# Row maxima of two key chunks taken as s1 + relu(s0 − s1) in a two-layer transformer kernel

## The chip, the cores and the metric

The kernel is written in Bass for one Trainium2 chip and runs on all 8 cores as one program. Every core computes the whole of layer 0 and, of layer 1, its own 256 of the 2048 tokens. The metric is device microseconds of the slowest core. Engines are called by their names in the profile: PE (TensorE, matrix products), DVE (VectorE), ACT (ScalarE), POOL (GpSimd), SP (SyncE, which issues most DMAs).

## The reference

Cut to what matters here, layer 0's attention, with B = 1, S = 2048, 16 heads of D = 8:

```python
scores = jnp.einsum('bthd,bshd->bhts', q, k * softmax_scale)
scores = scores + causal_mask                 # upper triangle -10000
attention = jax.nn.softmax(scores, axis=-1)
context = jnp.einsum('bhts,bshd->bthd', attention, v)
x = x + context @ Wout + bout + ffn(xn)       # ffn: 128 -> 512 -> 128 with ternary weights
```

Layer 1 (a linear attention, a causal softmax attention and a mixture of experts) follows and is not touched.

## The kernel before

**Tiles.** A softmax needs the largest score of each row. The kernel computes the scores twice: once with queries on the partitions, to reduce each row to its maximum along the keys, and once with keys on the partitions, to take exponentials and multiply them with the values. Queries and keys come in 4 chunks of 512 (`CH`); each float32 number is split into three bf16 parts, so that a head of 8 dimensions takes 48 rows, and two halves of the heads lie on partitions 0 and 64. Maxima and exponentials go by 16 jobs: a query chunk `cq` in the order 3, 2, 1, 0 (`ORDER`) and 4 heads `j`. Job 0 to 3 belong to chunk 3 and see four key chunks each; jobs 4 to 7 belong to chunk 2 and see three.

**A maximum unit** ("max" in `unit`) is one product of 128 queries of one head with up to 512 keys on PE (L863; on the diagonal chunk also two products with a mask, L873) into a PSUM bank, and one reduction of the bank to a column of `part_max` on DVE (L1062). Three banks (`slots`) rotate: the PE takes a bank again when the DVE has reduced the unit three before. A full key chunk is 16 such units of 128x512 for a job (4 query tiles, 2 head pairs, 2 halves). When a job's units are done, the DVE joins the chunks' columns, negates and splits them in two bf16 parts (L1070, L1081, L1083), the PE turns them (L879, "turn"), the DVE copies them out (L1087) and SP writes them into two rows of the query tile `qs` (L836), so that the second score product has the maximum already subtracted.

**Exponentials.** `scores` (L922) puts one 128x512 score tile into one of four banks (`SRING`), and ACT takes its exponential into `probs` (L991). Four tiles make a group; `product` (L944) multiplies the group with the values. `probs` has four places (`RING`). On the diagonal POOL clears a corner of the group first (L1025). The last group of a job is followed by a copy of the result on ACT (L1012), products on PE (L884) and a division on DVE (L1091, L1093). The feed-forward network shares the four banks: 16 "up" entries (PE L955, relu on ACT L1001, square on POOL) and 16 "down" entries (PE L961, copy on ACT L1006).

**Order.** Each engine's queue is in order. A planner (`Plan`, a beam search over a small cost model, run when the kernel is built) decides in which order units, scores, products and network entries stand; all engines' queues follow that one list. A unit of a job may stand any number of jobs ahead of that job's exponentials.

**Front.** `layer0_front` projects queries and keys, splits them (`PROJECTED` gives the order of the eight chunks), writes the parts to DRAM and reads them back in rows of 48 (`write_parts` L94, `stage_parts` L102, both on SP's queue). Three late query chunks are split between maximum units (`split_late`).

Of the kernel before, what the change touches and what calls it, by code (L numbers as in the profile page):

```python
# [13 lines left out]
P = 128  # L14
# [3 lines left out]
H, D = 16, 8  # L18
# [3 lines left out]
CH = 512  # L22
NC = S // CH
TC = CH // P
# [10 lines left out]
OT = OWN // P  # L35
# [69 lines left out]
def layer0_front(core, ps, c, x_chunks, first_weights, others, weights, qs, ks, rows_of, ones, wqkv, bias, bias_v, bout, w_fc,  # L105
                 w_proj, fbT, v, x, xn, cols, tern, m1, values, parts, parts_dram, q_staged, k_staged):
# [9 lines left out]
    LATE = PROJECTED.index((1, TOKENS[-1])) + 1  # L116
    st, mv = core.sb("n0_st", [P, T, 6]), core.sb("n0_mv", [P, T, 2])
# [16 lines left out]
        core.sem(f"p0_{n}") for n in ("mm", "moved", "high", "rested", "middle", "v_ready", "v_moved", "kb", "split"))  # L134
    stored = [core.sem(f"p0_stored{u}") for u in range(U)]
# [15 lines left out]
    def sync(sp):  # L151
# [21 lines left out]

        for u in range(LATE):
            write(u)
            if u:
                stage(u - 1)
        stage(LATE - 1)
        for u in range(LATE, U):
            write(u)  # L180
            stage(u)
        sp.wait_ge(ones_placed, 32)

    def scalar(act):
# [35 lines left out]
        middle_of(NC)  # L220
        for u in range(LATE, U):
            parts_of(u)
# [54 lines left out]
    def vector(dve):  # L277
# [51 lines left out]
        for u in range(2, LATE):  # L329
            subtract_high(dve, u)  # L330
            value_unit(u - 2)
            subtract_middle(dve, u)
        dve.wait_ge(small, 1)
        dve.tensor_copy(m1[:], ps[0:RANK, 6, 0:P]).then_inc(m1_moved, 1)
        value_unit(NC - 1)
        dve.wait_ge(v_moved, NC)
# [63 lines left out]
    return programs, tern_made, biased, late, [(sem, STORED) for sem in stored]  # L400
# [16 lines left out]
class State:  # L417
    __slots__ = ("mode", "issue", "half", "act", "dve", "pool", "slots", "banks", "first", "scored", "weighed", "taken",
                 "special", "ready", "moved", "exped", "clear", "turned", "squared", "turns", "used", "before", "event", "entry")

    def copy(self):
# [6 lines left out]
        other.used, other.before, other.event, other.entry = self.used, self.before, self.event, self.entry  # L428
        return other
# [43 lines left out]
class Plan:  # L473
# [6 lines left out]
    def __init__(self, width, order, units_of, groups_of, arrives, others=(), network=(), slots=(3, 1), search=(40, 500, 1.0)):  # L480
# [7 lines left out]
        self.units_of, self.groups_of = units_of, groups_of  # L488
# [3 lines left out]
        self.maxima = [(n, unit) for n, (cq, j) in enumerate(self.jobs) for unit in units_of[cq]]  # L492
        self.last_max_of = {n: f for f, (n, _) in enumerate(self.maxima)}
        self.total = (0, 0, 0)
# [3 lines left out]
    def first_state(self):  # L498
# [8 lines left out]
        state.turns, state.used, state.before, state.event, state.entry = frozenset(), (0, 0, 0), None, None, None  # L507
        return state

    def operands(self, n, unit):  # L510
        return max(self.arrives["q", self.jobs[n][0]], self.arrives["k", unit[2]])
# [9 lines left out]
    def choices(self, state):  # L521
# [5 lines left out]
        if state.first < len(self.maxima):  # L527
            n, unit = self.maxima[state.first]
            if self.last_max_of[n] != state.first or n < 2 or n - 2 in state.turns:
                at.append((max(in_rows, state.slots[0], self.operands(n, unit)), "max"))  # L530
        if state.scored < len(self.groups) * self.SB:
# [18 lines left out]
    def unit(self, state, kind, n, what=None):  # L550
        if kind == "max":
            prs, i, kc, w, masked, halves = what
# [5 lines left out]
            last = self.last_max_of[n] == state.first  # L558
            seen = state.reduced(end, len(halves) * w * len(prs), Clock.MAXIMA if last else 0)
            if last:  # L560
                state.special += ((seen, "turn", n),)
# [16 lines left out]
        state.event, state.entry = "unit", (kind, n, what)  # L578

# [38 lines left out]
    def step(self, before, what):  # L618
# [8 lines left out]
        elif what == "scores":  # L627
            self.scores(state)
        elif what == "product":
# [15 lines left out]
    def best(self, width, patience, spread):  # L645
        beam, done = [self.first_state()], None
        while beam:
            ahead = {}
            for state in beam:
# [7 lines left out]
                for when, what in at:  # L657
                    if when <= soon + patience:
                        further = self.step(state, what)
                        key = (further.first, further.scored, further.weighed, *further.taken, len(further.special))  # L660
# [6 lines left out]
    def collect(self, state):  # L667
# [6 lines left out]
        for event, entry in reversed(steps):  # L674
# [3 lines left out]
            elif event == "network":  # L678
                self.events.append((event, len(self.ring)))
                self.ring.append(entry)  # L680
            elif event == "scores":
# [10 lines left out]
        self.at = {entry: b for b, entry in enumerate(self.ring)}  # L692
        self.network_turned = {kind: u for u, (kind, n, _) in enumerate(self.units) if kind in ("fc", "lora", "pr")}
# [5 lines left out]
TOKENS = (3, 0, 1, 2)  # L699
PROJECTED = ((0, 3), (1, 3), (1, 0), (1, 1), (1, 2), (0, 2), (0, 1), (0, 0))  # L700

EVERY = Plan(CH, ORDER,
             [[(prs, i, kc, P * (i + 1) if kc == cq else CH, P * i if kc == cq else None, (half,))
               for kc in (cq, *range(cq)) for i in range(TC)
               for prs in (((0, 1),) if kc == cq and 2 * P * (i + 1) <= CH else ((0,), (1,))) for half in range(2)] for cq in range(NC)],
             [[(t, max(0, t - TC * cq) * P, P if t >= TC * cq else 0) for t in range(TC * (cq + 1))] for cq in range(NC)],
             {("q", 3): 0, ("k", 3): 3000, ("k", 0): 9000, ("k", 1): 15000, ("k", 2): 21000,
# [5 lines left out]
                [[((pr,), i, kc, CH, 0 if kc >= 2 * i else None, (0, 1))  # L713
                  for kc in ORDER for i in reversed(range(OT)) if kc < 2 * (i + 1) for pr in range(2)]],
                [[(t, t * OK, OK) for t in range(T)]],
                {("q", 0): 0, ("k", 3): 0, ("k", 2): 0, ("k", 1): 0, ("k", 0): 3000},
# [22 lines left out]
def attention(nc, core, ps, tag, plan, c, qs, ks, values, masks, wo, base, out, q_staged, k_staged, probs, probs_free=(),  # L739
              more_loads=None, loads_after=None, before=None, base_ready=None, network=None, others=None, aside=None, roots=None, between=None):  # L740
# [80 lines left out]
    with nc.Block() as block:  # L821
# [20 lines left out]
        def _(pe):  # L842
            q_here, k_here = set(), set()
            if before:
                before["tensor"](pe)

# [1125 lines left out]
```

## Time and profile before

| | us |
|---|---|
| median of 3 runs | 671.03 |
| lowest, highest run | 668.19, 721.16 |
| profiled execution, its slowest core (core 0) from first to last instruction | 664.2 |
| the same on the other cores | 657.4 to 663.4 |

The profile is one execution, so the shares and durations below are of the 664.2 us. What the runs measure beyond it, 671.03 − 664.2 = 6.8 us, lies around the span and is not in the trace. In a profile's rows a product on PE is pipelined and its end is modelled, so a PE that reads as busy may still have room.

### The profile page before, as it was taken

What the parts mean: (1) busy time and instruction counts of PE and PEld (TensorE: products, weight loads), DVE (VectorE), ACT (ScalarE), POOL (GpSimd) and SP (SyncE); (2) the same over time, 40 slices, a digit from 0 to 9 for tenths busy, and PEclk for the clock granted to TensorE, in tenths of its full rate; (3) what the DMA queues carried; (4) which work ended last, traced back from release to release, by engine and by line L of the source; (5) the groups of instructions that cost most, each with busy time, mean ns of one, the idle gap of its engine ahead of it and who ended that gap; (6) DMA issues with size and microseconds to landing.
All of it is one profiled execution on the core that took longest, in us unless ns stands there. A gap on an engine that the chain in (4) does not pass through costs nothing. (4 is left out here: it accounts for less than half of the span.)

```text
span 664.2 us, 12962 instructions; the slowest of 8 cores (657.4 to 664.2 us)
## 1 busy us (share of the span) xinstructions
PE 592.1 (89%) x4978; PEld 273.0 (41%) x4978; DVE 524.8 (79%) x1068; ACT 399.0 (60%) x911; POOL 122.1 (18%) x167
## 2 busy tenths in 40 slices
PE   3779899999999999999999999998795678998598
PEld 1433353232423242323333343443464224664497
DVE  4877888999999989998999989885486688771344
ACT  2511128888786978797888878784134125656242
POOL 3683330120101010101001111144243100000000
PEclk9967787999999899998999999995699759997699
DMA  5895530000000000000001200000049801141000
GB/s 137 228 244 136 127 58 1 1 2 1 2 1 2 1 2 2 1 1 2 2 1 29 102 2 1 2 3 0 6 97 244 188 1 35 65 143 51 1 1 9
DMA packets 35542, 32.13 MB, mean 48 GB/s; under 512 B 7156, under 2 KB 33924, under 8 KB 35220
## 3 DMA queue, kind: packets, MB, share of 16 engines
q1 hardware_dynamic: 31288, 23.95, 15.1%
q10 hardware_dynamic: 4192, 7.34, 3.5%
q8 instruction: 40, 0.66, 0.4%
q14 instruction: 22, 0.18, 0.1%
HBM read 21.17 MB, written 9.96 MB: 47 GB/s over the span
## 5 line engine op out<-in xcount | busy, mean ns | idle before, releaser
L1062 DVE TENSOR_REDUCE a_part_max<-psum 128x1 f32<-128x512 f32 (+5 forms) x624 | 396.3, 698 | 39.6 <-PE psum L873 22.3
L991 ACT ACTIVATE a_probs<-psum 128x512 f32<-128x512 f32 (+8 forms) x768 | 331.8, 529 | 120.8 <-PE psum L922 69.0
L863 PE MATMUL psum<-ks,queries 48*128 48x512 bf16 (+3 forms) x736 | 197.8, 381 | 20.2 <-DVE a_part_max L1062 11.4
L922 PE MATMUL psum<-queries,ks 50*128 50x512 bf16 (+15 forms) x896 | 178.3, 327 | 5.8 <-DMA queries<-a_max_rows 3.5
L944 PE MATMUL psum<-a_probs,values 128*9 128x512 f32 (+15 forms) x1792 | 178.0, 486 | 4.6 <-POOL a_probs L1025 2.9
L863 PEld LDWEIGHTS psum<-ks,queries 48*128 48x128 bf16 x736 | 52.8, 95 | 172.0 <-DVE a_part_max L1062 146.0
L922 PEld LDWEIGHTS psum<-queries,ks 50*128 50x128 bf16 x896 | 57.0, 96 | 74.2 <-ACT a_probs L991 43.0
L1025 POOL TENSOR_SCALAR_AFFINE_SELECT a_probs<-a_probs 128x512 f32<-128x512 f32 x64 | 40.8, 639 | 219.6 <-ACT a_probs L991 219.4
L944 PEld LDWEIGHTS psum<-a_probs,values 128*9 128x9 f32 x1792 | 30.0, 90 | 48.6 <-issue 27.4
L873 PE MATMUL psum<-future,rows 64*128 64x128 bf16 (+2 forms) x384 | 45.8, 223 | 0.0
L873 PEld LDWEIGHTS psum<-future,rows 64*128 64x128 bf16 x384 | 32.0, 99 | 12.3 <-issue 2.5
L1001 ACT ACTIVATE hidden<-psum 128x512 f32<-128x512 f32 x16 | 9.8, 610 | 26.7 <-PE psum L955 26.7
L1044 POOL TENSOR_TENSOR x<-a_down_out,x 128x128 f32<-128x128 f32 x16 | 7.8, 490 | 89.6 <-ACT a_down_out L1006 89.6
L1038 POOL TENSOR_TENSOR hidden<-hidden 128x512 f32<-128x512 f32 x16 | 16.7, 1043 | 35.3 <-ACT hidden L1001 35.3
L884 PE MATMUL psum<-ident,a_ctx_rows 128*128 128x36 f32 x144 | 21.0, 294 | 1.8 <-ACT a_ctx_rows L1012 1.8
L884 PEld LDWEIGHTS psum<-ident,a_ctx_rows 128*128 128x128 f32 x144 | 19.7, 211 | 6.6 <-issue 4.4
L961 PE MATMUL psum<-projT,hidden 128*128 128x128 f32 x128 | 22.0, 324 | 0.0
L1692 ACT ACTIVATE moe_silu<-psum 128x256 f32<-128x256 f32 x24 | 9.0, 384 | 21.4 <-PE psum L1673 15.6
L955 PE MATMUL psum<-cols,fcT 128*128 128x512 f32 x32 | 21.8, 769 | 0.0
L961 PEld LDWEIGHTS psum<-projT,hidden 128*128 128x128 f32 x128 | 18.7, 224 | 4.9 <-issue 2.2
L1006 ACT COPY a_down_out<-psum 128x128 f32<-128x128 f32 x16 | 4.4, 273 | 27.0 <-PE psum L961 26.9
L1732 DVE TENSOR_TENSOR moe_hidden<-psum,moe_silu 128x256 f32<-128x256 f32 x24 | 10.0, 424 | 11.8 <-ACT moe_silu L1692 11.7
(201 smaller groups left out, 506.3 us busy)
## 6 DMA issues: line engine op xcount, KB each, us to landing
ks<-parts SPq DMA_DIRECT2D x16, 384.0 KB, 7.2
parts<-a_probs SPq DMA_DIRECT2D x8, 384.0 KB, 3.2
queries<-parts SPq DMA_DIRECT2D x8, 384.0 KB, 6.2
parts<-a_probs SPq DMA_DIRECT2D x8, 256.0 KB, 3.7
queries<-in_tables ACTq DMA_DIRECT2D x1, 2048.0 KB, 7.6
parts<-parts SPq DMA_DIRECT2D x4, 384.0 KB, 4.4
gates<-in_wg ACTq DMA_DIRECT2D x1, 1536.0 KB, 6.8
ups<-in_wu ACTq DMA_DIRECT2D x1, 1536.0 KB, 7.8
```

The costliest lines, as they stand in the source:

```text
L863: ins = pe.matmul(ps[:, bank + b, m * w:(m + 1) * w], qs[rows(half, False), cq, 2 * j + pr, i * P:(i + 1) * P], ks[rows(half, False), 2 * ...
L873: ins = pe.matmul(ps[:, bank + b, 0:len(prs) * w].rearrange("p (m w) -> p m w", w=w)[:, :, masked + after:], c["rows64"][these, part], hid ...
L884: ins = pe.matmul(ps[:, bank, i * HR:(i + 1) * HR], ctx_rows[:, n % 2, i * P:(i + 1) * P], heads_of_rows, start=True, stop=True)
L922: ins = pe.matmul(bank[:, m, skip:W], ks[rows(half, True), 2 * j + pr, t * P:(t + 1) * P], qs[rows(half, True), cq, 2 * j + pr, skip:W], s ...
L944: ins = pe.matmul(ps[32 * g:32 * g + D + 1, O0, skip:W], values[:, t, HQ * j + g, :], probs[:, k % RING, g % 2, g // 2, skip:W], start=(t ...
L955: ins = pe.matmul(ps[:, bank_of(b), :], fcT[:, what * P:(what + 1) * P], cols[:, n * CH:(n + 1) * CH], start=True, stop=True)
L961: ins = pe.matmul(ps[:, bank_of(b), 0:P], relu[:, g, what * P:(what + 1) * P], projT[:, g, :], start=(g == 0), stop=(g == G - 1))
L991: act.activation(probs[:, k % RING, half, prs[0]:prs[-1] + 1, skip:W], ps[:, bank_of(b), :].rearrange("p (h q) -> p h q", h=HB)[:, :, skip:W],
L1025: pool.affine_select(out=corner, in_=corner, compare_op=ALU.is_ge, fill=0.0, base=0, pattern=[[0, 2], [0, 2], [1, masked]], channel_multip ...
L1038: pool.tensor_tensor(relu[:, g, :], relu[:, g, :], relu[:, g, :], ALU.mult).then_inc(squared, 1)
L1062: dve.tensor_reduce(part_max[live, b, :, kc].rearrange("p (h m i) -> p h m i", h=2, m=2)[:, halves[0]:halves[-1] + 1, prs[0]:prs[-1] + 1, ...
L1732: dve.tensor_tensor(hidden[:, u % (2 * HC), :], ps[:, u % G, OWN:], silu[:, u % G, :], ALU.mult).then_inc(mixed, 1)
```

## The change

Of the jobs of query chunks 3 and 2, key chunks 0 and 1 lie wholly in the past. For these the maximum over both chunks is now taken at once: max(s0, s1) = s1 + relu(s0 − s1). In place of the 16 units of chunk 0 and the 16 of chunk 1, a job has 16 "lifted" units: a product with the difference of the two key chunks (L940) into one of the four banks of the exponentials, its relu on ACT into one of 4 tiles of 128x512 (L1098, `LIFTS`), the product with chunk 1 as before into a maximum bank, and on DVE one instruction that adds the two and reduces the sum to its maximum (L1173). The difference of the keys is taken and split in the front, written to DRAM and staged like a key chunk ("gap", into `norms.hid`, which is free until layer 1's norms). The key chunks are projected in the order 3, 2, 0, 1 instead of 3, 0, 1, 2. The planner has a new kind of entry, "lift", in the ring of the exponentials.

```diff
+GAP = (0, 1)
+LIFTS = 4
+LIFTED = (4, 4, 4, 4, 4, 4, 4, 4)
+def lifted(n, i, kc):
+    return n < len(LIFTED) and i < LIFTED[n] and kc in GAP
...
-TOKENS = (3, 0, 1, 2)
-PROJECTED = ((0, 3), (1, 3), (1, 0), (1, 1), (1, 2), (0, 2), (0, 1), (0, 0))
+TOKENS = (3, 2, 0, 1)
+PROJECTED = ((0, 3), (1, 3), (1, 2), (1, 0), (1, 1), (0, 2), (0, 1), (0, 0))
...
+            for kc in (cq, *reversed(range(cq))) for i in range(TC) if not (lifted(n, i, kc) and kc == GAP[0])
...
 # sync of the front
+        write_gap()
         stage(LATE - 1)
+        stage_gap()
+        stage(first_keys)
...
 # scalar of the front
+        act.wait_ge(gap_made, 1)
+        act.copy(gap_parts[:, 0, :], gap_flat).then_inc(gap_high, 1)
         for u in range(LATE, U):
+            if u == LATE + 1:
+                act.wait_ge(gap_rested, 1)
+                act.copy(gap_parts[:, 1, :], gap_rest).then_inc(gap_middle, 1)
             parts_of(u)
...
 # vector of the front: three subtractions of 128x512 (gap_flat, gap_rest, gap_parts)
...
 # tensor
+                pe.matmul(ps[:, bank_of(b), 0:w], qs[rows(halves[0], False), cq, 2 * j + prs[0], i * P:(i + 1) * P],
+                          gap["keys"][rows(halves[0], False), 2 * j + prs[0], 0:w], start=True, stop=True,
+                          skip_group_check=True).then_inc(scored, 1)
...
 # scalar
+                elif kind == "lift":
+                    m = plan.ring[e][1]
+                    act.wait_ge(scored, e + 1)
+                    if m >= LIFTS:
+                        act.wait_ge(unit_used, plan.lift_units[m - LIFTS] + 1)
+                    act.activation(gap["lifted"][:, m % LIFTS, :], ps[:, bank_of(e), :], ACT.Relu).then_inc(exped, 1)
...
 # vector
+                    if lifted:
+                        m = plan.lift_units.index(u)
+                        dve.wait_ge(exped, plan.at["lift", m, None] + 1)
+                        raised = gap["lifted"][:, m % LIFTS, :]
+                        dve.tensor_tensor_reduce(out=raised, in0=ps[:, bank, :], in1=raised, scale=1.0, scalar=FLOOR, op0=ALU.add, op1=ALU.max,
+                                                 accum_out=part_max[:, b, row:row + 1, kc]).then_inc(unit_used, 1)
```

On DVE, the end of job 0's maxima and the start of job 1's; in the queue before, with L1062 the reductions and L1087 the copy that releases the first exponentials:

```order
L1062 TENSOR_REDUCE a_part_max<-psum 128x1 x20
L1070 TENSOR_REDUCE a_neg_max<-a_part_max 128x16
L1081 CAST a_max_parts<-a_neg_max 128x2x8
L1083 TENSOR_TENSOR a_max_parts<-a_neg_max,a_max_parts 128x2x8
L1062 TENSOR_REDUCE a_part_max<-psum 128x2 x2
L1087 COPY a_max_rows<-psum 32x128
L1062 TENSOR_REDUCE a_part_max<-psum 128x2 x2
L1062 TENSOR_REDUCE a_part_max<-psum 128x1 x56
```

The same place in the changed queue, where L1173 is the new sum and maximum (its two rows stand 16 times for job 0, the last two of them here) and L1176 the old reduction:

```order
L1173 ISA xn,a_part_max<-psum,xn 128x512
L1173 ISA a_part_max 128x1
L1173 ISA xn,a_part_max<-psum,xn 128x512
L1173 ISA a_part_max 128x1
L1184 TENSOR_REDUCE a_neg_max<-a_part_max 128x16
L1195 CAST a_max_parts<-a_neg_max 128x2x8
L1197 TENSOR_TENSOR a_max_parts<-a_neg_max,a_max_parts 128x2x8
L1176 TENSOR_REDUCE a_part_max<-psum 128x2
L1201 COPY a_max_rows<-psum 32x128
L1176 TENSOR_REDUCE a_part_max<-psum 128x2 x3
L1176 TENSOR_REDUCE a_part_max<-psum 128x1 x24
```

Ahead of the first copy stand 29 reductions and 16 lifted units where 62 reductions stood; each lifted unit is two instructions on DVE, the second of which reads nothing from a tile and writes one column. Behind it, a job of chunk 3 has 24 one-column reductions where it had 56.

On ACT, the start of the exponentials in the queue before (L1001 and L1006 are the network's, L991 the exponentials):

```order
L1001 ACTIVATE hidden<-psum 128x512 x4
L1006 COPY a_down_out<-psum 128x128
L991 ACTIVATE a_probs<-psum 128x512 x13
L1006 COPY a_down_out<-psum 128x128
L991 ACTIVATE a_probs<-psum 128x512 x3
L1006 COPY a_down_out<-psum 128x128
```

And changed, with L1098 the relu of a lifted unit, L1106 and L1111 the network and L1090 the exponentials:

```order
L1098 ACTIVATE xn<-psum 128x512 x3
L1106 ACTIVATE hidden<-psum 128x512
L1098 ACTIVATE xn<-psum 128x512
L1106 ACTIVATE hidden<-psum 128x512 x2
L1098 ACTIVATE xn<-psum 128x512 x2
L1090 ACTIVATE a_probs<-psum 128x512 x11
L1106 ACTIVATE hidden<-psum 128x512
L1090 ACTIVATE a_probs<-psum 128x512
L1098 ACTIVATE xn<-psum 128x512
L1090 ACTIVATE a_probs<-psum 128x512 x6
```

Ahead of the first exponential stand 18 of the 128 relus, 7 ups (12 before) and 4 downs (9 before). The other 110 relus stand among the first 208 of layer 0's 640 exponentials: the maxima of jobs 0 to 7 are done while the exponentials of jobs 0 to 2 and a quarter of job 3 run.

## Rows read from the trace of the kernel before

**Rows 1.** Busy time by stage, core 0: maxima alone, exponentials, layer 0's end.
```profile
core 0: us, PE busy (x) PEld busy (x) DVE busy (x) ACT busy (x) POOL busy (x), PEclk, DMA share, GB/s
37.00:98.00 61.00, 53.60 (x218) 24.52 (x216) 49.99 (x83) 9.68 (x22) 27.17 (x27) 0.74 0.61 136
98.00:443.00 345.00, 341.41 (x2910) 122.84 (x2908) 318.47 (x599) 284.38 (x628) 42.16 (x66) 0.97 0.02 8
443.00:479.00 36.00, 27.55 (x177) 12.86 (x172) 20.82 (x89) 13.86 (x39) 13.67 (x22) 0.62 0.01 1
```
**Rows 2.** Who waited for whom: total us, times, longest.
```profile
PEld psum L863 <- DVE a_part_max L1062: 146.0, 235, 3.1
ACT a_probs L991 <- PE psum L922: 69.0, 87, 4.3
PEld psum L922 <- ACT a_probs L991: 43.0, 101, 0.9
```
**Rows 3.** Groups of 98 to 443 us by form: busy us, mean ns | idle before.
```profile
L1062 DVE TENSOR_REDUCE a_part_max<-psum 128x1 f32<-128x512 f32 x396 | 244.3, 683 | 9.3 <-PE psum L863 6.2 <-PE psum L873 2.0
L1062 DVE TENSOR_REDUCE a_part_max<-psum 128x1 f32<-128x384 f32 x58 | 28.9, 550 | 3.2 <-PE psum L873 3.1
L1062 DVE TENSOR_REDUCE a_part_max<-psum 128x2 f32<-128x512 f32 x28 | 18.0, 687 | 2.3 <-PE psum L873 2.2
L1062 DVE TENSOR_REDUCE a_part_max<-psum 128x2 f32<-128x256 f32 x28 | 10.6, 419 | 0.4 <-PE psum L873 0.4
...
L991 ACT ACTIVATE a_probs<-psum 128x512 f32<-128x512 f32 x440 | 227.1, 621 | 34.1 <-PE psum L922 32.0
```
**Rows 4.** Timeline of DVE and ACT: job 0's maxima and the first exponential.
```profile
36.85 5.03 DVE L1062 TENSOR_REDUCE a_part_max<-psum 128x2 f32<-128x256 f32 x10 [4.28 <-PE psum L873]
...
93.44 0.20 DVE L1087 COPY a_max_rows<-psum 32x128 bf16<-32x128 bf16 x1
...
97.88 1.09 ACT L991 ACTIVATE a_probs<-psum 128x512 f32<-128x512 f32 x2 [0.92 <-PE psum L922]
```
**Rows 5.** DVE with two inputs or a few columns: timeline, then groups of the run.
```profile
500.87 0.68 DVE L1500 SCALAR_TENSOR_TENSOR queries<-psum,queries 128x512 f32<-128x512 f32 x1
501.47 0.68 DVE L1500 SCALAR_TENSOR_TENSOR gates<-psum,queries 128x512 f32<-128x512 f32 x1
...
L1515 DVE TENSOR_TENSOR parts<-queries,parts 128x512 bf16<-128x512 f32 x4 | 4.3, 1087 | 0.3 <-ACT parts L1413 0.3
L1510 DVE TENSOR_TENSOR queries<-queries,parts 128x512 f32<-128x512 f32 x4 | 2.7, 686 | 3.5 <-ACT parts L1413 3.5
L1180 DVE BATCH_NORM_AGGREGATE n_mv<-n_st 128x2 f32<-128x6 f32 x36 | 3.5, 158 | 0.3
```
**Rows 6.** ACT: the network's relu, a full stretch (timeline), and its window.
```profile
L1001 ACT ACTIVATE hidden<-psum 128x512 f32<-128x512 f32 x16 | 9.8, 610 | 26.7 <-PE psum L955 26.7
...
225.99 6.64 ACT L991 ACTIVATE a_probs<-psum 128x512 f32<-128x512 f32 x13 [0.15 <-PE psum L922]
...
220.00:240.00 20.00, 19.77 (x159) 5.05 (x157) 19.21 (x34) 19.53 (x40) 0.00 (x0) 1.00 0.00 1
```
**Rows 7.** SP's timeline (key parts written, then staged) and the landing time.
```profile
34.26 2.42 SPq L94 DMA_DIRECT2D parts<-a_probs  x3
38.68 6.43 SPq L102 DMA_DIRECT2D ks<-parts  x4
...
ks<-parts SPq DMA_DIRECT2D x16, 384.0 KB, 7.2
```
**Rows 8.** Timeline: layer 0's last exponentials and its last sum on DVE.
```profile
468.82 0.79 ACT L991 ACTIVATE a_probs<-psum 128x128 f32<-128x128 f32 x4 [1.72 <-PE psum L922]
...
478.14 0.69 DVE L1116 TENSOR_TENSOR x<-psum,x 128x512 f32<-128x512 f32 x1 [2.23 <-PE psum L907]
```
**Rows 9.** PE, the network's products: groups of the whole run.
```profile
L961 PE MATMUL psum<-projT,hidden 128*128 128x128 f32 x128 | 22.0, 324 | 0.0
...
L955 PE MATMUL psum<-cols,fcT 128*128 128x512 f32 x32 | 21.8, 769 | 0.0
```

More of the change, by code:

```diff
@@ L428, in copy @@
         other.used, other.before, other.event, other.entry = self.used, self.before, self.event, self.entry
+        other.lifts, other.raised = self.lifts, self.raised
         return other
@@ L551, in unit @@
         if kind == "max":
-            prs, i, kc, w, masked, halves = what
+            prs, i, kc, w, masked, halves, lifted = what
             begin = state.begin("rows", max(state.slots[0], self.operands(n, what)))
@@ L558, in unit @@
             last = self.last_max_of[n] == state.first
+            if lifted:
+                end = max(end, state.lifts[self.lift_of[state.first] % LIFTS] - Clock.LAND)
             seen = state.reduced(end, len(halves) * w * len(prs), Clock.MAXIMA if last else 0)
+            if lifted:
+                m = self.lift_of[state.first] % LIFTS
+                state.lifts = (*state.lifts[:m], seen, *state.lifts[m + 1:])
             if last:
@@ L578, in unit, with lift @@
         state.event, state.entry = "unit", (kind, n, what)
+    def lift(self, state):
+        m = state.raised
+        n, unit = self.maxima[self.lifting[m]]
+        begin = state.begin("rows", max(state.banks[0], self.operands(n, unit)))
+        end = state.rows(unit[5][0], begin, unit[3])
+        state.issue = begin + 10
+        seen = state.activated(max(end, state.lifts[m % LIFTS]), unit[3])
+        state.banks = state.banks[1:] + (seen,)
+        state.lifts = (*state.lifts[:m % LIFTS], seen, *state.lifts[m % LIFTS + 1:])
+        state.event, state.entry = "lift", m
+        state.raised += 1
     def linear(self, state, entry):
@@ L692, in collect @@
         self.at = {entry: b for b, entry in enumerate(self.ring)}
+        maxima = [u for u, (kind, _, _) in enumerate(self.units) if kind == "max"]
+        self.lift_units = [maxima[f] for f in self.lifting]
         self.network_turned = {kind: u for u, (kind, n, _) in enumerate(self.units) if kind in ("fc", "lora", "pr")}
@@ L1066, in unit @@
                     if not remaining[n]:
-                        keys = [max(v[2] for v in plan.units_of[cq] if v[1] == i) + 1 for i in range(TQ)]
+                        keys = [max(v[2] for v in plan.units_of[n] if v[1] == i) + 1 for i in range(TQ)]
                         dve.wait_ge(unit_used, u + 1)
@@ L1842, in build @@
                       network=(cols, fcT, projT, hidden, tern, m1, uT, gate, tern_made), aside=norms.early(), roots=norms.spread,
-                      between={14 * (i + 1): split for i, split in enumerate(late)})
+                      between={14 * (i + 1): split for i, split in enumerate(late)}, gap=gap)
         with ExitStack() as ctx1:
```

105 lines of the change are left out of this document (82 added, 23 removed).

## The prediction, made before the changed kernel was run

> **What bounds the kernel now.** I read the busy time by stage first. Three stages hold layer 0's attention [rows 1]. From 37 to 98 us the maxima of job 0 are taken and ACT does 9.68 us of work. From 98 to 443 us exponentials and maxima run side by side: DVE is busy 318.47 of 345 us (92.3%), ACT 284.38 (82.4%), PE 341.41. Until 479 us the last exponentials run. A PE that reads 99% may be a PE that waits, so the waits come next [rows 2]: the PE waits 146.0 us for the DVE to free a maximum bank (L863 on L1062) and only 43.0 us for ACT, and ACT waits 69.0 us for scores that stand on PE behind those held products. The chain in the long stage is therefore DVE reduction, PE, ACT; DVE is the bound and ACT, ten points behind, is the next. The forms say what DVE does there [rows 3]: 396 full reductions, 244.3 us, 0.617 us each (a mean of 683 ns, of which the next one covers a part). The timeline gives the edges: the copy of the first maxima at 93.44 us and the first exponential at 97.88 [rows 4]; the last exponentials from 468.82 and layer 0's last sum, which ends at 478.14 + 0.69 = 478.8 us [rows 8]. What follows, 185 us of layer 1, the change doesn't touch.
>
> **What goes from DVE.** 128 full reductions, 128 × 0.617 = 79 us. Another 128 become a sum and maximum (L1173), two instructions each. Rows of before show no such pair, so I bound its price p. Low: a sum of one PSUM and one SBUF tile of 128x512 lasts 0.68 us and its successor starts 0.60 us later [rows 5], and a tiny instruction adds 3.5 / 36 = 0.10, when it hides behind nothing; if it hides, p is 0.60. High: the slowest two-input form, 1.087 us, plus a tiny one unhidden, 0.158, is 1.245 us [rows 5]. I take 0.60 + 0.15 = **0.75**, near the first row, as the inputs are of its kind and the accumulator's read can hardly start early. Net on DVE: 128 × (0.617 − (0.75 − 0.617)) = 62 us less.
>
> The trace shows a DVE instruction that starts 0.60 us after one that lasts 0.68 [rows 5], so here the next did not wait for the first to end. The Trainium skill has two rules on this in "VectorE: DVE Perf Modes": under "The DRAIN you can't avoid", the next operation does not start until the pipeline is empty; under "Two Vector instructions with no wait between them", an instruction with an accumulator output counts as two, and one that is not held starts early. The trace agrees with the second for plain operations; no row shows an accumulator. By the first rule the pair costs its whole latency, and the sum would be rival 2's, 687 us against 674.
>
> **What is added on ACT.** 128 relus of 128x512. One lasts 0.610 us where the network does it, and in a full stretch 13 exponentials of the same shape take 6.64 us, so they start (6.64 − 0.62) / 12 = 0.50 apart [rows 6]. 18 relus stand ahead of the first exponential where ACT is idle anyway; 110 behind it, 55 us. Five ups and five downs of the network move behind the first exponential too: 5 × 0.50 + 5 × 0.28 = 3.9 us (the 0.28 is my estimate, half an up for a quarter of the columns). PE issues as many score-like products as before, since 128 differences take the place of 128 products.
>
> **The front.** Three subtractions on DVE (0.69 to 1.09 us each by [rows 5], 2.7 us), two copies on ACT and one more write and two more stagings on SP. Three writes issue in 2.42 us and four stagings in 6.43, and a staging lands 7.2 us after issue [rows 7]. I cost this at nothing. What hides it: DVE waits 4.28 us for keys ahead of its first reductions [rows 4], and the difference is wanted only after 28 reductions, near 62 us (36.9 + 28 × 0.6, plus the late splits), while its keys land near 52 to 55 by my estimate (the stagings of today end at 38.68 + 6.43 = 45.1, those of the difference would stand about there, 7.2 to land, and 2.4 more for the write). On SP the staging of the two chunks and of late queries stands behind the wait for the difference; if that cover goes, the start is late by as much, one for one, a few us at the most.
>
> **The sum.** Start: 32 reductions fewer and 16 pairs more, 97.9 − 32 × 0.617 + 16 × 0.75 = **90.2 us**.
>
> Lifted stretch, in which jobs 1 to 7 take their maxima beside 208 of the 640 exponentials: DVE has 76 full reductions (46.9 us), 28 of 384 columns at 0.498, 14 and 13 paired ones at 0.643 and 0.378 [rows 3] (28 us), 6 us of small work, together 81; and 112 pairs, 84. That is 165 us, and at today's 92.3% share 178.8. ACT has there 110 × 0.50 = 55, about 93 us of exponentials and 8 of the rest, 157: DVE stays the bound of this stretch by a little.
>
> Second stretch, with 432 exponentials, where only 102 us of DVE are left: ACT is the bound. All of ACT behind the first exponential is 284.4 + 13.9 [rows 1] + 55 + 3.9, less 7 for starting 0.50 instead of 227.1 / 440 = 0.516 apart in full stretches [rows 3, 6], 350 us; less 157, 193 remain. ACT has reached 19.53 of 20 us (97.6%) in a window [rows 6]; DVE as a bound has 92.3%. I take 95%: **203 us**.
>
> Close: from the last group to the last sum, 9.2 us, kept [rows 8].
>
> 90.2 + 178.8 + 203.2 + 9.2 = 481.4 us against 478.8, so +2.6. The profiled execution has 664.2 us, and 6.8 us lie around it up to the median of 671.03: 664.2 + 2.6 + 6.8 = **674 us**, no change that can be told, as a measurement of this kernel can tell about 2% (13.4 us: 658 to 684). The 62 us saved on DVE go into an ACT that becomes the bound, and into two stretches with opposite bounds: DVE first, ACT after.
>
> **Rivals.** 1. *Faster: the two stretches fill up.* With the pair at 0.68 and both at 97.6%: 89.1 + 161 + 197.7 + 9.2 = 457, −22, **649 us**. For it: ACT is at 97.6% whenever scores are there [rows 6], and the PE's 146 us of waits for DVE shrink [rows 2]. Against: relu and exponentials now share four banks, and every relu must wait for the DVE's sum four lifts before.
>
> 2. *Slower: the pair costs its full latency.* The accumulator is read after the sum has left the pipeline, and the next sum starts after that: 0.69 + 0.16 = 0.85 us [rows 5]. Place: the lifted stretch on DVE. 91.8 + 176.2 / 0.923 + 203.2 + 9.2 = 495, +16, **687 us**. A tenth of a us in p is worth 1.6 + 112 × 0.1 / 0.923 = 13.7 us, so it decides (+2%) from a pair of 0.83 us. For it: the two instructions depend on each other. Against: the 0.60 us spacing of the nearest row.
>
> 3. *Much slower: the sum runs like the slow two-input form,* p = 1.245: 98.1 + 220.4 / 0.923 + 203.2 + 9.2 = 549, +70, **741 us**. Against: that row's output is bf16 and its inputs lie in SBUF; the float32 subtraction beside it takes 686 ns [rows 5].
>
> 4. *PE was the bound already,* its 99% being real: then the stretch from first exponential to last sum keeps its length, starts 7.7 us earlier, and takes in ten network entries at 22.0 / 16 and 21.8 / 16, 1.4 us each [rows 9], 14 us: +6, **677 us**. Against: the 146 us of waits for DVE [rows 2].
>
> **How the numbers follow.** Forecast 0.42, of which 0.04 fall beyond 2% on each side; rival 1 0.22, rival 2 0.25, rival 3 0.04, rival 4 0.07. Faster: 0.04 + 0.20 = 0.24. Slower: 0.04 + 0.21 + 0.04 = 0.29. Within 2%: the rest, 0.47 (with 0.02 of rival 1 and 0.04 of rival 2, which run up to the bound). The range goes from rival 1's 648 to 703, which is rival 2 with both stretches at 90% (91.8 + 195.6 + 214.4 + 9.2 = 511, +32). It leaves out rival 3 and the outer ends. The forecast's own range is 660 to 688.
>
> **What would show it.** Right: first exponential near 90 us; pairs of L1173 about 0.75 us apart when nothing holds them; relus of about 0.61 us; the last L1173 near 269 us with DVE over 90% busy up to there and ACT over 90% after; layer 0's last sum near 481 us, and 185 us behind it as before. Wrong: pairs of 0.83 us or more (rival 2), ACT over 97% throughout (rival 1), a first exponential after 95 us (the front's cover gone), or long waits of ACT for scores while both DVE and ACT are below 85%, which would mean that neither sets the time but the four banks that relus and exponentials share, or PE. A PE that waits more may also be granted less clock: in the closing stage it had 0.62 against 0.97 in the long one [rows 1].

## The result, and the profile after

| | before | changed |
|---|---|---|
| median of the runs, us | 669.61 | 688.96 |
| lowest, highest run | 667.15, 721.16 | 686.23, 692.96 |
| ratio to before, 95% interval | | 1.0274 (1.0202 to 1.0347) |
| profiled execution, slowest core | 664.2 (core 0) | 688.5 (core 4) |
| first exponential, mean of the 8 cores | 96.2 | 91.8 |
| start of layer 0's last sum, mean of the 8 cores | 473.7 | 491.3 |
| from the one to the other | 377.5 | 399.5 |

The changed kernel is 2.7% slower. With a fourth run the median before is 669.61 us, where the prediction had 671.03; the ratio is of the fast runs and leaves out the slow ones (721.16 and 692.96 us). The prediction gave 674 us and a range of 648 to 703; the time lies in the range, 15 us above the point, and on the side that had a chance of 0.29. Layer 0 holds the loss: behind its last sum core 4 has 688.5 − 502.1 = 186 us, core 0 before had 185.

The windows of the changed kernel's slowest core, cut at the first exponential, the last lifted unit, the last reduction and the end of the last sum; they answer to [rows 1]:

```profile
core 4: us, PE busy (x) PEld busy (x) DVE busy (x) ACT busy (x) POOL busy (x), PEclk, DMA share, GB/s
94.60:258.30 163.70, 162.65 (x1275) 61.87 (x1271) 147.06 (x375) 159.16 (x342) 22.07 (x32) 0.98 0.01 2
258.30:387.30 129.00, 128.12 (x1208) 47.40 (x1200) 101.68 (x206) 117.01 (x260) 13.24 (x21) 0.99 0.02 6
387.30:502.10 114.80, 99.01 (x662) 33.95 (x654) 26.17 (x107) 74.84 (x188) 28.32 (x44) 0.78 0.04 15
94.60:502.10 407.50, 389.78 (x3129) 143.22 (x3125) 274.90 (x686) 351.01 (x787) 63.63 (x97) 0.93 0.02 7
```

The reader is to see three things. ACT's total is 351.0 us, where 350 was worked out. The lifted stretch took 163.7 us where 178.8 was forecast. And behind the last reduction stand 114.8 us in which DVE is almost free (26.17), ACT is busy 65% and the granted clock is 0.78; before, 39 us remained after the last reduction, at 439.7 us:

```profile
439.70:478.80 39.10, 30.85 (x201) 15.11 (x199) 22.76 (x97) 15.89 (x45) 14.73 (x23) 0.65 0.01 1
```

Inside the end of the changed kernel, in steps of 15 us:

```profile
409.00:424.00 15.00, 12.87 (x73) 3.15 (x73) 2.52 (x7) 8.40 (x20) 3.13 (x5) 0.68 0.00 0
424.00:439.00 15.00, 13.82 (x96) 3.85 (x92) 0.55 (x2) 11.97 (x29) 2.56 (x4) 0.87 0.00 1
439.00:454.00 15.00, 13.69 (x93) 3.19 (x89) 0.00 (x0) 12.17 (x30) 3.19 (x5) 0.89 0.01 2
454.00:469.00 15.00, 13.07 (x105) 5.52 (x107) 4.26 (x16) 10.44 (x31) 5.08 (x8) 0.89 0.00 0
469.00:484.00 15.00, 11.03 (x69) 4.09 (x73) 4.61 (x19) 7.43 (x20) 4.97 (x8) 0.61 0.01 1
```

From 439 to 454 us DVE does nothing at all, and still ACT has 12.17 of 15 us: exponentials that have PE to themselves don't run at ACT's pace.

The new instructions by form (busy, mean ns, idle before), which answer to [rows 3, 5 and 6], and the first pairs of job 0 on DVE's timeline:

```profile
L1173 DVE CUSTOM_DVE_ANT_0 xn<-psum,xn 128x512 f32<-128x512 f32 x128 | 81.9, 687 | 7.9 <-PE psum L960 5.7 <-ACT xn L1098 1.2
L1173 DVE DVE_READ_ACCUMULATOR2_ANT a_part_max<- 128x1 f32 x128 | 10.6, 83 | 0.0
L1098 ACT ACTIVATE xn<-psum 128x512 f32<-128x512 f32 x128 | 70.2, 619 | 4.6 <-PE psum L940 4.0
```

```profile
64.47 0.68 DVE L1173 CUSTOM_DVE_ANT_0 xn<-psum,xn 128x512 f32<-128x512 f32 x1
65.07 0.08 DVE L1173 DVE_READ_ACCUMULATOR2_ANT a_part_max<- 128x1 f32 x1
65.07 0.68 DVE L1173 CUSTOM_DVE_ANT_0 xn<-psum,xn 128x512 f32<-128x512 f32 x1
65.68 0.08 DVE L1173 DVE_READ_ACCUMULATOR2_ANT a_part_max<- 128x1 f32 x1
```

A pair costs 0.61 us from start to start (64.47, 65.07, 65.68): the accumulator's read and the next sum start at the same time, before the sum ahead has ended. The trace bears out what the Trainium skill says in "VectorE: DVE Perf Modes", under "Two Vector instructions with no wait between them", that such an operation is two instructions and that one that is not held starts early: the next sum starts 0.61 us after one that is shown as 0.68 us long. The pipeline flush that the Trainium skill has there under "The DRAIN you can't avoid" does not show here.

The start, on SP, DVE and PE (the copy of job 0's maxima, the write that loads them, the first scores):

```profile
77.77 1.58 SPq L94 DMA_DIRECT2D parts<-a_probs  x3
85.31 0.84 SPq L102 DMA_DIRECT2D queries<-parts  x2
86.19 0.47 SPq L1955 DMA_DIRECT2D g<-in_g  x1
...
87.65 1.44 SPq L920 DMA_DIRECT2D queries<-a_max_rows  x2
```
```profile
83.08 0.21 DVE L1201 COPY a_max_rows<-psum 32x128 bf16<-32x128 bf16 x1 [1.81 <-PE psum L976]
```
```profile
93.89 1.03 PE L1019 MATMUL psum<-queries,ks 50*128 50x512 bf16 x4 [7.78 <-DMA queries<-a_max_rows]
```

The copy is done at 83.3 us, ten earlier than before [rows 4]. But SP's queue is in order, and the last late query chunk is written at 77.77, waits until it has landed, and is staged at 85.31; then come three small loads, and only at 87.65 the maxima's write. PE waits 7.78 us. From the end of the copy to the first exponential 4.2 us passed before (93.64 to 97.88) and 11.3 now (83.29 to 94.6), so that some 7 of the ten us are lost there.

### The profile page after: what moved, and what is told of

It reads as the page before. It is cut to its first block and busy times, and to the rows that moved or that the text cites. A ratio compares the mean times of both kernels' runs of the same rounds, so it can differ in the third digit from the quotient of the medians.

```text
span 688.5 us, 13357 instructions; the slowest of 8 cores (671.1 to 688.5 us)
## 1 busy us (share of the span) xinstructions
PE 605.4 (88%) x4978; PEld 275.8 (40%) x4978; DVE 452.5 (66%) x1072; ACT 457.8 (66%) x1041; POOL 122.9 (18%) x167
## 5 line engine op out<-in xcount | busy, mean ns | idle before, releaser
L1090 ACT ACTIVATE a_probs<-psum 128x512 f32<-128x512 f32 (+8 forms) x768 | 330.8, 540 | 98.8 <-PE psum L1025 48.7
L1176 DVE TENSOR_REDUCE a_part_max<-psum 128x1 f32<-128x512 f32 (+4 forms) x368 | 240.7, 708 | 54.9 <-PE psum L970 39.5
L1019 PE MATMUL psum<-queries,ks 50*128 50x512 bf16 (+15 forms) x896 | 187.9, 333 | 15.8 <-DMA queries<-a_max_rows 11.4
L1041 PE MATMUL psum<-a_probs,values 128*9 128x512 f32 (+15 forms) x1792 | 181.5, 495 | 7.3 <-POOL a_probs L1130 6.7
L960 PE MATMUL psum<-ks,queries 48*128 48x512 bf16 (+3 forms) x608 | 162.8, 375 | 18.8 <-DVE a_part_max L1176 8.7
L1019 PEld LDWEIGHTS psum<-queries,ks 50*128 50x128 bf16 x896 | 59.1, 95 | 141.8 <-ACT a_probs L1090 91.9
L1173 DVE CUSTOM_DVE_ANT_0 xn<-psum,xn 128x512 f32<-128x512 f32 x128 | 81.9, 687 | 7.9 <-PE psum L960 5.7
L960 PEld LDWEIGHTS psum<-ks,queries 48*128 48x128 bf16 x608 | 43.8, 95 | 103.3 <-DVE a_part_max L1176 54.8
L1098 ACT ACTIVATE xn<-psum 128x512 f32<-128x512 f32 x128 | 70.2, 619 | 4.6 <-PE psum L940 4.0
L1205 DVE RECIPROCAL a_rden<-psum 128x16 f32<-128x16 f32 (+1 forms) x20 | 4.9, 246 | 69.8 <-PE psum L981 69.7
L940 PE MATMUL psum<-hid,queries 48*128 48x512 bf16 x128 | 35.9, 388 | 0.2 <-ACT a_probs L1090 0.2
L1106 ACT ACTIVATE hidden<-psum 128x512 f32<-128x512 f32 x16 | 9.7, 607 | 27.9 <-PE psum L1052 27.6
```

The costliest lines, as they stand in the source:

```text
L940: pe.matmul(ps[:, bank_of(b), 0:w], qs[rows(halves[0], False), cq, 2 * j + prs[0], i * P:(i + 1) * P], gap["keys"][rows(halves[0], False), ...
L960: ins = pe.matmul(ps[:, bank + b, m * w:(m + 1) * w], qs[rows(half, False), cq, 2 * j + pr, i * P:(i + 1) * P], ks[rows(half, False), 2 * ...
L1019: ins = pe.matmul(bank[:, m, skip:W], ks[rows(half, True), 2 * j + pr, t * P:(t + 1) * P], qs[rows(half, True), cq, 2 * j + pr, skip:W], s ...
L1041: ins = pe.matmul(ps[32 * g:32 * g + D + 1, O0, skip:W], values[:, t, HQ * j + g, :], probs[:, k % RING, g % 2, g // 2, skip:W], start=(t ...
L1090: act.activation(probs[:, k % RING, half, prs[0]:prs[-1] + 1, skip:W], ps[:, bank_of(b), :].rearrange("p (h q) -> p h q", h=HB)[:, :, skip:W],
L1098: act.activation(gap["lifted"][:, m % LIFTS, :], ps[:, bank_of(e), :], ACT.Relu).then_inc(exped, 1)
```

## The experiments

Two theories stood at first: the exponentials left without maxima are slow (1), and ACT, with 59 us more to do over the whole execution (busy 399.0 us before, 457.8 now; the expectations below say 62), is the bound (2). A third, that PE bounds layer 0, came from the prediction's rival 4, and a fourth was the front. The twelve kernels were timed in three groups, each beside the kernel before, which had a median of 670.13 us with ahead3, relu64, nolift and half, of 669.12 with both64, prod64, filler and split8, and of 671.04 with the other four.

| kernel | median, us | ratio to before, 95% interval |
|---|---|---|
| ahead3 | 673.86 | 1.0065 (1.0041 to 1.0090) |
| relu64 | 689.73 | 1.0292 (1.0255 to 1.0329) |
| nolift | 671.20 | 1.0010 (0.9991 to 1.0030) |
| half | 660.05 | 0.9840 (0.9803 to 0.9877) |
| both64 | 684.79 | 1.0235 (1.0173 to 1.0297) |
| prod64 | 685.68 | 1.0269 (1.0188 to 1.0351) |
| filler | 704.17 | 1.0525 (1.0463 to 1.0588) |
| split8 | 688.43 | 1.0273 (1.0203 to 1.0343) |
| red64 | 652.99 | 0.9750 (0.9710 to 0.9789) |
| three64 | 683.82 | 1.0217 (1.0170 to 1.0265) |
| half_sp | 655.56 | 0.9796 (0.9761 to 0.9830) |
| half_sp_ahead2 | 659.00 | 0.9840 (0.9801 to 0.9879) |

**ahead3: the same work in another order.**

```diff
+    def near(self, state, n):
+        k = min(state.scored // self.SB, len(self.groups) - 1)
+        return n <= self.groups[k][0] + self.AHEAD      # 3
...
-            if (self.last_max_of[n] != state.first or ...
+            if self.near(state, n) and ((self.last_max_of[n] != state.first or ...
```

> The changed kernel's work, with one rule more in the planner: a maximum or a lifted unit may stand at most three jobs ahead of the exponentials that are being scored. 39 exponentials then follow the last maximum in the order, where the changed kernel has 180 and the kernel before 42. Theory 1 (exponentials that have no maxima left beside them run slowly, since PE's scores and products and ACT alternate and the granted clock falls): the exponentials' end shrinks from 92 us to 35 to 45 us, and the time falls by 12 to 22 us, to 667 to 677. Theory 2 (ACT is the bound, its 62 us of added work count wherever they stand): no change within 1%, 682 to 696. Theory 3 (PE is the bound through all of layer 0, its work being the same): no change either, but PE without waits for ACT.

673.86 us, 15 below the changed kernel, as theory 1 gave. Its windows, cut as above:

```profile
core 7: us, PE busy (x) PEld busy (x) DVE busy (x) ACT busy (x) POOL busy (x), PEclk, DMA share, GB/s
93.20:302.10 208.90, 206.16 (x1570) 73.85 (x1566) 149.90 (x381) 201.87 (x434) 26.30 (x39) 0.97 0.01 2
302.10:446.90 144.80, 143.26 (x1365) 53.61 (x1365) 103.33 (x210) 133.57 (x314) 22.82 (x36) 1.00 0.05 16
446.90:484.00 37.10, 29.05 (x196) 14.90 (x196) 21.77 (x96) 14.71 (x42) 14.22 (x23) 0.71 0.01 1
```

The end has shrunk from 114.8 to 37.1 us, with the busy time of DVE and ACT over the whole way unchanged (275 and 350 us). So the place of the maxima among the exponentials cost the changed kernel 12 to 15 us: 12 from the first exponential to the last sum as a mean of the cores (399.5 to 387.4), 15 in the medians. What this order doesn't give back is the rest: it is still 0.65% above the kernel before.

**relu64, both64, prod64: who bounds the lifted stretch?**

```diff
 # relu64 (also in both64)
-act.activation(gap["lifted"][:, m % LIFTS, :], ps[:, bank_of(e), :], ACT.Relu)
+act.activation(gap["lifted"][:, m % LIFTS, 0:64], ps[:, bank_of(e), 0:64], ACT.Relu)
 # both64
-raised = gap["lifted"][:, m % LIFTS, :]
+raised = gap["lifted"][:, m % LIFTS, 0:64]
-dve.tensor_tensor_reduce(out=raised, in0=ps[:, bank, :], in1=raised, ...
+dve.tensor_tensor_reduce(out=raised, in0=ps[:, bank, 0:64], in1=raised, ...
 # prod64, the product with the difference alone
-pe.matmul(ps[:, bank_of(b), 0:w], ..., gap["keys"][..., 0:w], ...
+pe.matmul(ps[:, bank_of(b), 0:64], ..., gap["keys"][..., 0:64], ...
```

> The relu of a lifted unit takes 64 columns of 512 (the other 448 stay as the tile had them), same order, waits and products: ACT is relieved of 128 x about 0.3 to 0.38 us, 38 to 48 us. Theory 1 (slow end): only the lifted stretch can gain, and there DVE with 148 of 164 us is next, so -4 to -12 us: 677 to 685. Theory 2 (ACT is the bound): -35 to -48, 641 to 654. Theory 3 (PE is the bound): less than -4.

> As relu64, and the sum and maximum of a lifted unit on DVE also takes 64 columns of 512, so that both ACT (some 0.35 us) and DVE (some 0.45 us) are relieved at each of the 128 lifted units; PE's products are all there. If ACT and DVE together bound the lifted stretch (from the first exponential to the last lifted unit, 162 to 164 us), it falls to 115 to 135 us and the time to 645 to 665. If PE bounds it, it stays within 6 us and the time at 682 to 692.

> The product with the difference writes 64 columns of 512 (relu and sum run over all 512), so that PE is relieved of 128 x 448 columns, 0.15 to 0.2 us each. If PE bounds the lifted stretch: 10 to 25 us shorter, 664 to 680. If DVE or ACT does: within 4 us, 683 to 692.

None of them moved the time by more than 0.7% of the changed kernel's. The lifted stretch in relu64, both64 and prod64, from a window each of its slowest core:

```profile
92.10:253.70 161.60, 159.98 (x1271) 60.63 (x1271) 146.37 (x373) 126.33 (x342) 22.01 (x32) 0.98 0.01 2
```
```profile
92.70:253.10 160.40, 158.69 (x1271) 58.85 (x1271) 99.63 (x374) 125.85 (x342) 21.95 (x32) 0.98 0.01 2
```
```profile
92.10:257.90 165.80, 161.83 (x1275) 61.67 (x1271) 147.44 (x375) 159.11 (x342) 22.01 (x32) 0.96 0.01 2
```

The columns are those of the windows above. In relu64 ACT's share of the stretch falls from 97% to 78%, in both64 DVE's also falls, from 90% to 62%, and the stretch stays at 160 to 162 us. Theory 2 fell here: an engine that read 97% was not the bound, nor were the two together. Theory 1 missed here too: it gave relu64 4 to 12 us of gain, and there was none in the time. prod64 missed what it was to show if PE were the bound: with work taken from PE alone the stretch has 165.8 us, 2 more than in the changed kernel. That is what its expectation gave for DVE or ACT as the bound, and both64 speaks against these. prod64 takes columns from one product only, and the product that stands beside it, on the other half of the rows, still has all of them; whether that is why was not tried.

**nolift: the front and the order of the chunks alone.** `LIFTED` is all zeros.

> No unit is lifted, all else as in the changed kernel: chunks projected 3, 2, 0, 1, the difference made, written and staged but not used. Theory 1 and 2: the time of the kernel before within 1%, 664 to 678, first exponential at 97 to 103 us. Theory 4 (front and order of chunks cost what was lost): above 680.

671.20 us against 670.13, the same; the first exponential stood at 96.3 us as a mean of the cores and the last sum at 473.6, where before had 96.2 and 473.7. The front's new work is hidden as long as job 0's maxima are done no earlier than before, and theory 4 fell.

**half: 64 lifted units.**

```diff
-LIFTED = (4, 4, 4, 4, 4, 4, 4, 4)
+LIFTED = (2, 2, 2, 2, 2, 2, 2, 2)
```

> Two query tiles of four are lifted, 64 lifted units for 128. 47 exponentials follow the last maximum. ACT has some 31 us less than in the changed kernel, DVE some 31 more. Theory 1: the end is as short as before and DVE is relieved beside it: 652 to 668, faster than the kernel before. Theory 2: half of the loss, 676 to 684. Theory 3 (PE): at or above the kernel before, 668 to 680.

660.05 us, 1.6% faster than before (an interval clear of 1, but less than 2%) and 4% faster than the full change. The first exponential (91.1 us, mean) is as early as in the changed kernel, and from there to the last sum the cores need 371.4 us, where the change took 399.5 and before 377.5. Theory 1's 652 to 668 held. Theory 3, PE, gave 668 to 680 and missed: PE has as many score products as before and four more of the network's entries behind the first exponential (9 ups and 8 downs stand ahead of it, 12 and 9 before), and its way is 6 us shorter all the same.

**red64: was DVE the bound before the change?** This is the kernel before.

```diff
+                    read = 64 if masked is None and network else w
-                      ... .rearrange("p h (m w) -> p h m w", w=w), AX.X, ALU.max
+                      ... .rearrange("p h (m w) -> p h m w", w=w)[:, :, :, 0:read], AX.X, ALU.max
```

> The kernel before the change, with the reductions of the unmasked maximum units over the first 64 of 512 columns (the other 448 are left out of the maxima), order and products unchanged. DVE loses about 0.45 us at each of some 390 reductions behind the first exponential, 175 us. If DVE bounded the kernel before, as the prediction's first part said, the way from the first exponential to layer 0's last sum falls from 381 us to 330 to 350, where ACT with 298 us is next. If PE was the bound already (rival 4), it stays at 370 to 381. The start gets earlier in either case, by 5 to 20 us.

The whole way from the first exponential to the last sum, in the kernel before and in red64:

```profile
97.90:478.80 380.90, 369.06 (x3082) 135.80 (x3081) 339.35 (x688) 298.35 (x667) 55.83 (x87) 0.94 0.02 7
```
```profile
92.20:462.70 370.50, 354.32 (x3081) 129.91 (x3077) 201.74 (x687) 297.06 (x667) 55.84 (x87) 0.96 0.02 7
```

DVE lost 137.6 us of work and the way got 10 us shorter on these two cores, 7 as a mean over the cores (377.5 to 370.6). That is what the expectation gave for rival 4 (370 to 381) and far from what it gave for DVE as the bound (330 to 350). DVE at 54% and ACT at 80% were then both far from full. So DVE was not what set the pace before: its relief was worth some 7 us there and 7 at the start (first exponential at 89.0 us, mean), 14 of the 18 us by which the median fell. And the row on which the prediction leaned, PE's weight loads waiting for DVE [rows 2], fell only from 146.0 us to 117.0, both over the whole execution:

```profile
PEld psum L863 <- DVE a_part_max L1063: 117.0, 160, 2.7
```

These are waits of the load that stands ahead of the products, and such a wait can lie under products that still run. In the kernel before:

```profile
224.55 1.05 PE L944 MATMUL psum<-a_probs,values 128*9 128x512 f32 x8
225.52 0.09 PEld L863 LDWEIGHTS psum<-ks,queries 48*128 48x128 bf16 x1 [0.86 <-DVE a_part_max L1062]
225.53 0.39 PE L863 MATMUL psum<-ks,queries 48*128 48x512 bf16 x1
...
225.76 0.38 PE L863 MATMUL psum<-ks,queries 48*128 48x512 bf16 x1
```

The load at 225.52 has 0.86 us of waiting for DVE put down to it, and until 225.60 the products with the values ran. The waits of loads and products for DVE in the long stage before, 98 to 443 us:

```profile
PEld psum L863 <- DVE a_part_max L1062: 107.2, 191, 1.7
PE psum L863 <- DVE a_part_max L1062: 0.8, 4, 0.3
```

The 107.2 us overstate what DVE cost there, as red64 shows. The 0.8 us can't stand in their place: a product of 512 columns is shown as 0.39 us long, and the next one of the same line starts 0.23 us after it (225.53 and 225.76), so that a PE with short stops still reads busy.

half, with 371.4 us, has thus reached the length that the kernel has with its reductions cut to an eighth of their columns.

**three64: PE relieved as well.** On top of both64:

```diff
+wide = skip + 64 if gap and not late_rows and t and skip < W - 64 else W
-ins = pe.matmul(ps[..., O0, skip:W], values[...], probs[..., skip:W], ...
+ins = pe.matmul(ps[..., O0, skip:wide], values[...], probs[..., skip:wide], ...
```

> As both64 (relu and sum of the lifted units over 64 columns), and the products with the values take 64 columns of their width, but for a job's first group: PE is relieved by about 0.8 us at each of some 140 groups. If PE bounds the lifted stretch when ACT and DVE are relieved, it falls from 160 to 125 to 140 us, and the stretch from there to the last reduction, where ACT reads 91%, from 128 to 115 to 123. If the order of waits between the engines sets the pace (a ring that turns around scores, relu and sum), it stays within 6 us. The end (111 us in both64) shortens if PE's work sets it, to 75 to 95; if waits and a falling clock do, by less than 10.

```profile
93.40:244.40 151.00, 147.96 (x1274) 62.90 (x1271) 99.77 (x375) 125.88 (x342) 21.92 (x32) 0.87 0.01 2
244.40:380.40 136.00, 132.09 (x1210) 61.16 (x1210) 101.89 (x206) 118.23 (x260) 13.27 (x22) 0.71 0.02 7
380.40:490.30 109.90, 96.68 (x653) 40.85 (x652) 25.80 (x106) 73.91 (x187) 28.24 (x44) 0.57 0.03 14
```

It doesn't decide. The granted clock fell with the products' columns, to 0.87, 0.71 and 0.57 in the three stretches where both64 had 0.98, 1.00 and 0.82, and PE still reads 97 to 98% in the first two. The first stretch got 9 us shorter even at the lower clock, less than the 20 to 35 of the first expectation and more than the 6 of the second. The second stretch got 8 us longer, and the end, 109.9 us against 110.6, is what was expected if waits and a falling clock set it. So PE's work as the bound is not shown: with ACT and DVE relieved nothing was gained in the lifted stretch, but with a product of PE's cut (prod64) neither. Either PE's products in the order in which they stand or the round trips between the engines in a fixed order may set the pace, and no run tells the two apart.

**filler: the clock of the end.**

```diff
+def filler():
+    if gap and last_max < issued and issued < len(units):
+        pe.wait_ge(unit_used, issued - SLOTS + 1)
+        pe.matmul(ps[:, slot(issued), 0:CH], ks[rows(0, False), 0, 0:P], ks[rows(0, False), 0, 0:CH], ...
...
+                if kind == "product":
+                    filler()
```

> The changed kernel, and once the maxima are all issued PE has one more product of 512 columns, which nothing reads, ahead of each of the 45 products with the values left. If the lowered clock makes the end slow, the granted clock there rises from 0.78 to over 0.9 and the end (115 us from the last reduction on) shortens by 5 to 15 us in spite of the added products: 674 to 685. If it is the alternation of PE and ACT alone, it gets longer by 2 to 10 us: 690 to 700.

```profile
384.90:513.10 128.20, 116.99 (x708) 35.90 (x700) 26.34 (x107) 75.53 (x188) 28.27 (x44) 0.73 0.03 11
```

704.17 us, 15 more than the changed kernel, beyond either expectation. The end grew from 114.8 to 128.2 us and the granted clock was 0.73, not higher. More products ahead of the waits don't mend the clock here. The trace has 46 added products, so each cost 0.29 us of the end, and PE's work there is on the path. Why the clock falls there stays open.

**split8, half_sp and half_sp_ahead2: the start, and a best version.**

```diff
-between={14 * (i + 1): split for i, split in enumerate(late)}
+between={8 * (i + 1): split for i, split in enumerate(late)}
...
         for u in range(LATE, U):
             write(u)
+        for u in range(LATE, U):
             stage(u)
...
+                if cq not in q_here:
+                    pe.wait_ge(*q_staged[cq])
+                    q_here.add(cq)
```

The first edit alone is split8; the others, the wait of the lifted product for its queries among them, belong to the two half_sp kernels, which lift two tiles of four; half_sp_ahead2 also has the rule of ahead3, with 2 in place of 3.

> The three late query chunks are split by DVE behind maximum units 8, 16 and 24 where the changed kernel has 14, 28 and 42, so that SP has staged them before job 0's maxima are copied out, and the write of those no longer waits on SP's queue behind the last staging. First exponential 4 to 6 us earlier, at 85 to 90 us, and the time by as much: 682 to 686. If the late staging is hidden anyway: 687 to 691.

688.43 us, no gain. The first exponential stood at 90.8 us as a mean of the cores, 1 earlier. The maxima's write was hardly waiting for DVE's splits (on core 4 of the changed kernel SP waited 2.1 us for the last of them): SP wrote, waited for the landing and staged, three times over, and that chain alone ends where it did:

```profile
66.89 0.83 SPq L102 DMA_DIRECT2D queries<-parts  x2
67.76 1.99 SPq L94 DMA_DIRECT2D parts<-a_probs  x3
76.03 0.83 SPq L102 DMA_DIRECT2D queries<-parts  x2
76.91 1.97 SPq L94 DMA_DIRECT2D parts<-a_probs  x3
84.84 0.83 SPq L102 DMA_DIRECT2D queries<-parts  x2
...
87.18 1.44 SPq L920 DMA_DIRECT2D queries<-a_max_rows  x2
```

> As half (two query tiles of four lifted); late query chunks are split behind units 8, 16 and 24, and SP writes all three before it stages the first, so that each staging no longer waits for its own write alone and job 0's maxima are written behind a shorter queue. If SP's chain of writes and stagings sets the first exponential, as split8 says, it comes at 84 to 89 us (93.0 in half) and the time is 4 to 8 us lower, 652 to 656. If not, 658 to 662.

> As half_sp, and maxima stand at most two jobs ahead: the last maximum has the equivalent of 12.5 full exponentials behind it, 29 in half. By theory 1 an exponential in the end costs about 0.9 us and one beside maxima 0.6, so 3 to 6 us less than half_sp: 647 to 653. If the shorter reach makes PE wait for maxima instead, 2 to 8 us more than half_sp.

half_sp has a ratio of 0.9796, half 0.9840 and half_sp_ahead2 0.9840, with intervals that overlap: the three are not told apart. The change to SP's queue works there (its stagings end near 70 us), but job 0's maxima are copied only at 87.9 to 89.8 us, where half has 81.3 to 88.0, so that nothing is left to wait for them and nothing is gained: the first exponential stood at 92.5 us, mean. half_sp's 655.56 us lie in the expected 652 to 656, but not for the expected reason. From there to the last sum half_sp has 370.2 us and half_sp_ahead2 371.7, so the shorter reach, expected to save 3 to 6 us, gives nothing either. All three beat both kernels, the kernel before by 1.6 to 2.0%.

## Why the prediction came out as it did

- **The bound** was the step that failed. "DVE is the bound" rested on its 92.3% and on the 146.0 us of waits [rows 1, 2]. red64 shows that with DVE at 54% the way shortens by 10 us of 381, and both64 that the lifted stretch of the changed kernel takes 160.4 us with 99.6 us of DVE's work where it took 163.7 with 147.1. The waits are those of weight loads, and red64 left 117.0 us of them. What sets the pace instead stays open. Rival 4, PE, set at 0.07 because of those waits, comes nearest: it gave 14 us more on the way from the first exponential to the last sum, and the mean over the cores grew by 22 in the changed kernel and by 10 in ahead3. But prod64 and half speak against PE's work alone.
- **DVE's saving.** The pair at 0.75 us: 0.61 from start to start, 0.72 as busy time ((81.9 + 10.6) / 128). Below the estimate and above the low end; rivals 2 and 3 did not occur. DVE's busy time over the whole execution fell by 72.3 us (524.8 to 452.5), forecast 62. It mattered little, since DVE did not decide.
- **ACT's added work** was right in its total, 351.0 us against 350, with relus of 619 ns against 610. Its parts missed in opposite directions: the 110 relus behind the first exponential hold 60.5 us of ACT, not 55, and the rest came out nearly 5 us lower.
- **The front** was right in its cost and wrong in one place: nothing is lost by the added staging in nolift, but the start came at 94.6 us on the slowest core, not 90.2, and 4.4 us earlier than before as a mean of the cores, not 7.7. The write that waits behind SP's late stagings was not in the working; before, the copy came ten us later and met an empty queue.
- **The lifted stretch** took 163.7 us, forecast 178.8: 15 less. The forecast had 165 us of DVE's work there, stretched by DVE's share. DVE's work came to 147.06, mostly by the cheaper pair (112 × 0.14 = 16 us), but the stretch didn't follow from it: with 99.6 us, in both64, it takes 160.4.
- **The second stretch** is the term that was mis-sized most. From 258.3 us to the end of the exponentials, some 9.6 us ahead of 502.1, it took 234 us; the forecast was 203, ACT at 95%. ACT reached 91% while maxima were left and 65% in the end. The order had moved the maxima forward, so that 180 exponentials followed the last maximum instead of 42; ahead3 shows that this cost 12 to 15 us. Why exponentials without maxima run slower than ACT is not shown.
- **The sum.** +4.4 (start), −15 (lifted), +31 (second) and +0.4 (close): layer 0 ended at 502.1 us on the slowest core, 21 behind the forecast's 481.4. Misses of opposite sign cancelled in part, so that the time lies inside the range is luck in part. The measured 688.96 us are 2 above rival 2's 687, but not by rival 2's mechanism.
- **What is open.** Between ahead3 (387.4 us from the first exponential to the last sum, mean) and half (371.4) 16 us remain, in nearly the same number of exponentials behind the last maximum. Six more entries of the network stand behind the first exponential in ahead3 (7 ups and 4 downs ahead of it, 9 and 8 in half), at 1.4 us of PE each [rows 9] some 8 us. The other 8 may be ACT, which reads 90% over ahead3's way, or the four banks that relus and exponentials share. Neither was isolated.

## What to carry to other kernels

An engine that reads 92% and has others waiting for it is the bound only if relieving it moves the time; cut its work in a probe (here the reductions to 64 columns) before the work is moved to another engine. A wait at a weight load can lie under products that still run, and the products' own row reads busy across short stops, so neither is the price of the wait. Where an order is planned, faster maxima can run ahead and leave the other engine's work to a stretch of its own; of the two amounts tried here, the one that kept both side by side (half) was the faster.

## What was not expected of the hardware

The granted clock fell where products were cut to fewer columns, from 0.98, 1.00 and 0.82 in both64 to 0.87, 0.71 and 0.57 in three64, and the time stayed within 0.2% (684.79 and 683.82 us): of PE's levels of 1.2 and 2.4 GHz it ran mostly at the lower one in three64's end. In the filler run added products left the clock in the end at 0.73, against 0.78 without them.
